# Second feed-forward on eight Trainium2 cores: down product two units behind its up product, four buffers between

## What was changed

In the second feed-forward, down(q - 2) follows up(q), and the additions to `X` follow with it. `mid_hi` and `mid_lo` hold four units, in the columns that a chunk of 256 tokens left unused, and `mid32` is doubled to hold four. The transposes of chunk 1, its hidden and gate products, and what VectorE and ScalarE do for them, come one unit later (experts 5 to 7 in place of 4 to 6); its gate and route begin in unit (1, 0) in place of (0, 7), with three route steps at a time; route rows come after up(1, 3) in place of up(1, 2). The transposes of chunk 1 go to bank 5 in place of 4. The first feed-forward keeps its lag of one and its two buffers.

```diff
-        mid32 = part_of_shared(HT, CHUNK)
+        mid32 = part_of_shared(2, HT, CHUNK)
...
-        ROUTE_AT = {(1, 0): 6, (1, 1): 1, (2, 0): 1, (2, 1): 2}
-        INPUT_BANKS = {(1, 0): (6, 7, 6), (1, 1): (4, 5, 6), (2, 0): (7, 7, 7), (2, 1): (4, 7, 6)}
+        ROUTE_AT = {(1, 0): 6, (1, 1): 1, (2, 0): 1, (2, 1): 3}
+        INPUT_BANKS = {(1, 0): (6, 7, 6), (1, 1): (4, 5, 6), (2, 0): (7, 7, 7), (2, 1): (5, 7, 6)}
+        INPUT_AT = {1: 4, 2: 5}
...
-        UNIT_BUFFERS = {1: 1, 2: 2}
+        UNIT_BUFFERS = {1: 1, 2: 4}
+        MID_BUFFERS = {1: 2, 2: 4}
+        DOWN_LAG = {1: 1, 2: 2}
+
+        def buffer_columns(n, q):
+            width = CHUNK // (MID_BUFFERS[n] // 2)
+            return slice(width * (q % (MID_BUFFERS[n] // 2)), width * (q % (MID_BUFFERS[n] // 2) + 1))
 
         def units_of(n, c, q, first, last):
-            start = width_of(n, c) * (q % UNIT_BUFFERS[n])
-            return mid32[:, first:last, start:start + width_of(n, c)]
+            if n == 1:
+                return mid32[:, 0, first:last, :]
+            return mid32[:, (q // 2) % 2, first:last, buffer_columns(n, q)]
+
+        def mid_of(mid, n, q, first, last):
+            return mid[:, (q * 2 // MID_BUFFERS[n]) % 2, first:last, buffer_columns(n, q)]
... # ffn_pe
-                    if e:
-                        down(c, e - 1)
-                    elif c:
-                        down(0, EXPERTS - 1)
+                    behind = c * EXPERTS + e - DOWN_LAG[n]
+                    if behind >= 0:
+                        down(*divmod(behind, EXPERTS))
...
-                    if c == 0 and 4 <= e <= 6:
-                        (pe_ffn_transposes, pe_ffn_hidden, pe_ffn_gate)[e - 4](pe, n, 1)
+                    if c == 0 and 0 <= e - INPUT_AT[n] <= 2:
+                        (pe_ffn_transposes, pe_ffn_hidden, pe_ffn_gate)[e - INPUT_AT[n]](pe, n, 1)
...
-            down(CH - 1, EXPERTS - 1)
+            for behind in range(CH * EXPERTS - DOWN_LAG[n], CH * EXPERTS):
+                down(*divmod(behind, EXPERTS))
... # ffn_act
-                    if (n, c, e) in ((1, 0, 7), (2, 0, 6)):
+                    if (n, c, e) == (1, 0, 7):
                         act_ffn_hidden_hi(act, n, 1)
...
-                    if q >= 2:
-                        act.wait_ge(f["dn_full"], q - 1)
+                    if q >= MID_BUFFERS[n]:
+                        act.wait_ge(f["dn_full"], q + 1 - MID_BUFFERS[n])
...
+                        if (n, c, e, k) == (2, 0, 7, 0):
+                            act_ffn_hidden_hi(act, n, 1)
...
-                    if (n, c, e) == (2, 0, 4):
+                    if (n, c, e) == (2, 0, 5):
                         act_ffn_transposed(act, 2, 1)
...
-                    if (n, c, e) in ((1, 0, EXPERTS - 1), (2, 1, 0)):
+                    if (n, c, e) in ((1, 0, EXPERTS - 1), (2, 1, 1)):
                         act_route_exp(act, n, 1)
... # ffn_dve
                         if (c, e) == (0, 7):
+                            dve_ffn_hidden_lo(dve, 2, 1)
+                        if (c, e) == (1, 0):
                             dve_ffn_gate(dve, 2, 1)
                             small = route_weights(dve, 2, 1)
-                        if (c, e) in ((0, 7), (1, 0)):
-                            pace = 4
+                        if c:
+                            pace = STEPS_TO_EXP // 4
...
-                    if (n, c, e) in (..., (2, 0, 3), (2, 1, 1)):
+                    if (n, c, e) in (..., (2, 0, 3), (2, 1, 2)):
                         finish(small)
...
-                    if (n, c, e) == (2, 0, 5):
+                    if (n, c, e) == (2, 0, 6):
                         dve_ffn_hidden(dve, 2, 1)
-                    if (n, c, e) == (2, 0, 6):
-                        dve_ffn_hidden_lo(dve, n, 1)
...
-                    if e:
-                        if (n, c, e) == (2, 1, 1):
-                            add(0, EXPERTS - 1)
-                        add(c, e - 1)
-                        if e == ROUTE_AT[n, c] + 1:
-                            add_bias(c, e)
-                    elif c and n == 1:
-                        add(0, EXPERTS - 1)
+                    behind = c * EXPERTS + e - DOWN_LAG[n]
+                    if behind >= 0:
+                        add(*divmod(behind, EXPERTS))
+                    if e == ROUTE_AT[n, c] + 1:
+                        add_bias(c, e)
```

More of the change, by code:

```diff
@@ L446, in down @@
                 s, q = e % 2, c * EXPERTS + e
+                hi, lo = mid_of(mid_hi, n, q, 0, HT), mid_of(mid_lo, n, q, 0, HT)
                 if n == 1 and c == 0:
@@ L455, in down @@
                             o, cols = bank[4 + s][:, P * t:P * (t + 1)], slice(P * t, P * (t + 1))
-                            m_h, m_l = mid_hi[:, s, ht, cols], mid_lo[:, s, ht, cols]
+                            m_h, m_l = hi[:, ht, cols], lo[:, ht, cols]
                             pe.matmul(o, m_h, w2_hi[:, e, ht, :], start=(ht == 0 and t == 0), stop=False,
@@ L538, in ffn_act @@
                 for e in range(EXPERTS):
-                    s, q = e % 2, c * EXPERTS + e
+                    q = c * EXPERTS + e
                     if n == 1 and c == 0 and e in NEXT_PIECE:
@@ L563, in ffn_act @@
                             if n == 1:
-                                act.activation(mid_hi[:, s, ht, 0:width], bank[ht][:, 0:width], ACT.Relu,
+                                act.activation(mid_of(mid_hi, n, q, ht, ht + 1)[:, 0, :], bank[ht][:, 0:width], ACT.Relu,
                                                bias=b1[:, HT * e + ht:HT * e + ht + 1]).then_inc(f["hi_act"], 1)
@@ L567, in ffn_act @@
                             act.wait_ge(f["mid32_ready"], q * HT + last)
-                            act.activation(mid_hi[:, s, first:last, 0:width], units_of(n, c, q, first, last),
+                            act.activation(mid_of(mid_hi, n, q, first, last), units_of(n, c, q, first, last),
                                            ACT.Identity).then_inc(f["hi_act"], 1)
+                        if (n, c, e, k) == (2, 0, 7, 0):
+                            act_ffn_hidden_hi(act, n, 1)
                     if (n, c, e) == (1, 0, 0):
                         act_fold_bias(act)
-                    if (n, c, e) == (2, 0, 4):
+                    if (n, c, e) == (2, 0, 5):
                         act_ffn_transposed(act, 2, 1)
@@ L649, in parts @@
             def parts(c, e, between, n_between):
[L651 to L654, removed]
+                q = c * EXPERTS + e
+                if q >= MID_BUFFERS[n]:
+                    dve.wait_ge(f["dn_full"], q + 1 - MID_BUFFERS[n])
                 for k, (first, last, hi_by, lo_by) in enumerate(PARTS[n]):
-                    hi, lo = mid_hi[:, s, first:last, 0:width], mid_lo[:, s, first:last, 0:width]
+                    hi, lo = mid_of(mid_hi, n, q, first, last), mid_of(mid_lo, n, q, first, last)
                     units = units_of(n, c, q, first, last)
@@ L682, in add_bias @@
                 dve.wait_ge(f["b2_full"], c + 1)
-                dve.wait_ge(f["added"], c * EXPERTS + e)
+                dve.wait_ge(f["added"], c * EXPERTS + e + 1 - DOWN_LAG[n])
                 dve.tensor_tensor(Xc, bank[6][:, 0:P * tiles].rearrange("p (t d) -> p t d", t=tiles), Xc,
@@ L745, in ffn_dve @@
                         dve_fold_bias_lo(dve)
-                    if (n, c, e) in ((1, 0, 1), (1, 0, 3), (1, 1, 0), (1, 1, 2), (1, 1, 7), (2, 0, 3), (2, 1, 1)):
+                    if (n, c, e) in ((1, 0, 1), (1, 0, 3), (1, 1, 0), (1, 1, 2), (1, 1, 7), (2, 0, 3), (2, 1, 2)):
                         finish(small)
@@ L758, in ffn_dve @@
                             attn_dve_project(dve, 2 * (e - 5))
-                    if e:
-                        if (n, c, e) == (2, 1, 1):
-                            add(0, EXPERTS - 1)
-                        add(c, e - 1)
-                        if e == ROUTE_AT[n, c] + 1:
-                            add_bias(c, e)
-                    elif c and n == 1:
-                        add(0, EXPERTS - 1)
+                    behind = c * EXPERTS + e - DOWN_LAG[n]
[3 more added lines that the diff above has]
+                        add_bias(c, e)
                     if (n, c) == (1, 1) and e >= 5:
                         attn_dve_project(dve, 2 * (e - 5) + 1)
-            add(CH - 1, EXPERTS - 1)
+            for behind in range(CH * EXPERTS - DOWN_LAG[n], CH * EXPERTS):
+                add(*divmod(behind, EXPERTS))
             if n == 1:
@@ L786, in ffn_pool @@
                 for e in range(EXPERTS):
-                    s, q = e % 2, c * EXPERTS + e
-                    first, last, width = *PARTS[n][0][0:2], width_of(n, c)
+                    q = c * EXPERTS + e
+                    first, last = PARTS[n][0][0:2]
                     wait_part(pool, n, "hi", q, 0)
[L790 to L793, removed]
+                    if q >= MID_BUFFERS[n]:
+                        pool.wait_ge(f["dn_full"], q + 1 - MID_BUFFERS[n])
```

(2 more changed lines are left out.)

## What the kernel has to compute

```python
def ffn(x, W_in, b_in, W_gate, b_gate, W1, b1, W2, b2, W_out, b_out):   # D = 128, D_MOE = 512, 8 experts
    t = (x @ W_in + b_in).reshape(B * S, -1)
    probs = softmax(t @ W_gate + b_gate)
    topv, topi = top_k(probs, 2)
    route = zeros_like(probs).at[rows, topi].set(topv / sum(topv))
    mid = relu(einsum('nd,edh->neh', t, W1) + b1)          # the up product
    eout = einsum('neh,ehd->ned', mid, W2) + b2            # the down product
    return einsum('ne,ned->nd', route, eout) @ W_out + b_out

x = x + 0.5 * ffn(layernorm(x))
x = x + attention(layernorm(x))
x = x + 0.5 * ffn(layernorm(x))
```

## Where the time went without the edit

| what | value |
|---|---|
| median of 3 executions | 291.82 us (291.2 to 292.24) |
| the profiled execution | 292.27 us |
| its span on the slowest core, number 2 | 290.4 us (other cores 284.3 to 289.6) |
| TensorE matmul busy, share of span | 253.2 us, 87% |
| VectorE | 230.5 us, 79% |
| ScalarE | 192.6 us, 66% |
| GpSimd | 103.1 us, 35% |
| the chain of waits by engine | PE 53%, DVE 23%, ACT 8%, issue 5%, POOL 5%, DMA 4% |

### One profiled run, no edit

The page is one execution under the profiler, slowest core; times in us unless marked ns, Lnnn a source line. Parts: engine busy times, 40 slices in busy tenths (PEclk is TensorE's granted clock), DMA queues, the critical chain, the costliest instruction groups (busy, mean ns, idle before and its releaser), DMA issues.

```text
span 290.4 us, 7646 instructions; the slowest of 8 cores (284.3 to 290.4 us)
## 1 busy us (share of the span) xinstructions
PE 253.2 (87%) x2970; PEld 187.5 (65%) x2970; DVE 230.5 (79%) x672; ACT 192.6 (66%) x367; POOL 103.1 (35%) x113
## 2 busy tenths in 40 slices
PE   0499999999999999958699798979999996897894
PEld 0175787776776567723467466747777775785794
DVE  3327999998799999997877979897789369567665
ACT  2229999888998989543555345535767776376582
POOL 6150203000031033855999724323433043133341
PEclk9999999999999999995999999979999999799999
DMA  6993000000000000000000000000000000000000
GB/s 137 227 350 139 3 3 0 2 2 0 3 2 0 3 2 0 3 0 0 2 1 3 0 2 3 2 0 3 2 2 2 3 2 0 2 1 2 20 0 20
DMA packets 3219, 6.94 MB, mean 24 GB/s; under 512 B 240, under 2 KB 1904, under 8 KB 3184
## 3 DMA queue, kind: packets, MB, share of 16 engines
q1 hardware_dynamic: 3184, 6.45, 7.8%
HBM read 6.19 MB, written 0.26 MB: 22 GB/s over the span
## 4 chain that ended last, share of the span: by engine, by line
PE 53%; DVE 23%; ACT 8%; issue 5%; POOL 5%; DMA 4%; SPq 1%; ACTq 0%; DVEq 0%
PE PS L1201 6%; PE PS L457 5%; PE PS L460 4%; PE PS L459 4%; DVE mid_lo L664 4%; DMA stage_km<-w 4%; ACT shared L561 4%; PE PS L441 4%; PE PS L442 4%; PE PS L443 4%; PE PS L1183 4%; PE PS L300 3%; PE PS L1186 3%; PE PS L1151 3%; POOL stage_km L947 2%
## 5 line engine op out<-in xcount | busy, mean ns | idle before, releaser
L561 ACT ACTIVATE shared<-PS,par 128x512 f32<-128x512 f32 (+1 forms) x128 | 72.4, 593 | 13.2 <-PE PS L443 10.8
L457 PE MATMUL PS<-weights,mid_hi 128*128 128x128 bf16 x384 | 66.8, 220 | 6.5 <-DVE mid_lo L664 4.5
L1229 ACT ACTIVATE PT<-PS 128x512 f32<-128x512 f32 x80 | 45.1, 596 | 34.4 <-PE PS L1186 19.0
L460 PE MATMUL PS<-weights,mid_lo 128*128 128x128 bf16 x384 | 66.8, 220 | 0.0
L459 PE MATMUL PS<-weights,mid_hi 128*128 128x128 bf16 x384 | 66.8, 220 | 0.0
L664 DVE TENSOR_TENSOR mid_lo<-shared,mid_hi 128x512 bf16<-128x512 f32 x80 | 57.7, 729 | 4.3 <-ACT mid_hi L564 3.8
L564 ACT ACTIVATE mid_hi<-PS,par 128x512 bf16<-128x512 f32 x64 | 46.4, 726 | 0.0
L457 PEld LDWEIGHTS PS<-weights,mid_hi 128*128 128x128 bf16 x384 | 37.7, 98 | 10.7 <-issue 7.0
L441 PE MATMUL PS<-t_hi,weights 128*128 128x512 bf16 (+1 forms) x128 | 42.3, 331 | 0.4 <-ACT shared L561 0.4
L442 PE MATMUL PS<-t_lo,weights 128*128 128x512 bf16 (+1 forms) x128 | 42.1, 329 | 0.0
L443 PE MATMUL PS<-t_hi,weights 128*128 128x512 bf16 (+1 forms) x128 | 41.9, 327 | 0.0
(11 more groups left out here) (147 smaller groups left out, 484.6 us busy)
## 6 DMA issues: line engine op xcount, KB each, us to landing
stage_km<-w SPq DMA_DIRECT2D x8, 512.0 KB, 13.0
par<-p SPq DMA_DIRECT2D x1, 904.5 KB, 12.5
X<-x SPq DMA_DIRECT2D x2, 256.0 KB, 8.1
c<-k SPq DMA_DIRECT2D x1, 297.0 KB, 4.1
out<-X SPq DMA_DIRECT2D x2, 128.0 KB, 1.8
par<-p SPq DMA_DIRECT2D x1, 236.5 KB, 6.5
```

The lines of the kernel that those rows point to most:

```text
L457: pe.matmul(o, m_h, w2_hi[:, e, ht, :], start=(ht == 0 and t == 0), stop=False, skip_group_check=True)
L460: ins = pe.matmul(o, m_l, w2_hi[:, e, ht, :], start=False, stop=(ht == HT - 1), skip_group_check=True)
L561: act.activation(units_of(n, c, q, ht, ht + 1)[:, 0, :], bank[ht][:, 0:width], ACT.Relu, bias=b1[:, HT * e + ht:HT * e + ht + 1]).then_inc ...
L1229: act.activation(PT[:, i % RING, :, :], bank[4 + i % 2].rearrange("p (j q) -> p j q", j=4), ACT.Exp).then_inc(a["exp_done"], 1)
```

## Forecast, written ahead of the run

The prediction took TensorE to bound the second feed-forward once its inputs flow, delayed by VectorE's small steps. It summed 291.8 - 5.8 + 0.8 = 286.8 us, between 284.2 and 290.0.

## Timing with the edit

Run time went up by 1.4%.

| what | before | after |
|---|---|---|
| median | 292.03 us | 295.58 us |
| ratio, 95% interval | | 1.0144 (1.012 to 1.0167) |
| the profiled execution | 292.27 us | 295.54 us |
| its span on the slowest core | 290.4 us (core 2) | 293.8 us (core 3) |
| from the last PT x vaug matmul of attention to the end, median of 8 cores | 60.2 us | 64.4 us |

The kernel became 1.4% slower. The last two lines are worked out on each core as its span less the end of its last matmul PS<-PT,vaug: in the slowest core before 290.4 - (228.99 + 1.24) = 60.2 us, after 293.8 - (227.16 + 1.24) = 65.4 us. It isolates the second feed-forward from attention, whose end lies between 224 and 230 us, by core, in both kernels.

A forecast was written before the change was run, and what follows sets the result against it.

The forecast's parts named there:

- TensorE is the bound, at 2.65 us a unit, and VectorE's steps make it wait: Second feed-forward: up products in a row start 2.65 us apart; TensorE falls behind at VectorE's small steps of chunk 1.
- The chain from exponential to route rows is as long as before: Route of chunk 1: three steps instead of four, twelfth behind its unit's second difference, chain unchanged, no gain expected.
- about 0.8 us lost there and at the first up product of chunk 1: Route and first up product of chunk 1, whose input arrives one unit later: about 0.8 us lost.
- The lag gives VectorE a whole unit more; 4.5 us of waits and slow clock go, 1.3 at the end: 5.8 us: Second feed-forward: a lag of two gives VectorE 2.65 us more before each down product; 5.8 us gained in all.
- the waits: TensorE's waits of 0.43 and 2.89 us before down products: of the first 3.3 us nearly all should go.
- the clock, for which 1.2 us were taken: Slow clock of 0.72 over 6 us behind the long wait: at most 1.7 us to gain, 1.2 taken.
- the end: After the last up product: one more down product fills TensorE's wait, and that up product stands 1.3 us earlier.
- The strongest way to the other side: 293: Turn of chunks: later input and route hold ScalarE and TensorE about 3 us each, chunk 0's waits move there; slower 0.06.

## Afterwards

### Why the prediction was wrong

**What decided it.** The kernel went from 292.03 to 295.58 us, where 286.8 was forecast, because the change also moved the input and route of the second chunk one unit later and slowed the route's steps from four to three between two VectorE instructions. That placement alone, without the lag, took 295.36 us beside 291.01 of the kernel before; the lag of two alone took 288.94. In what follows the stage is the stretch from attention's last matmul to the end, median of 8 cores: 60.2 us before and 64.4 after. The larger part is the pace: with the transposes' bank put right, going back to four steps brought the stage from 62.1 to 56.8 us, 5.3 us. Being one unit later was then no loss, as these 56.8 us are less than the 57.9 of the lag alone. The smaller part is the bank: with bank 4 for bank 5 alone the stage fell from 64.4 to 62.1 us.

**TensorE is the bound, at 2.65 us a unit, and VectorE's steps make it wait: right.** In the changed kernel undisturbed up products still start 284.55 - 281.90 = 2.65 us apart, and every large wait of TensorE is on VectorE, or on ScalarE that waits for VectorE.

**"The chain from exponential to route rows is as long as before"; about 0.8 us lost there and at the first up product of chunk 1: the main error.** I had seen that the route's twelfth step, on which ScalarE's exponential waits, would come behind the unit's second difference, and still took the chain behind it as unchanged. It was 268.68 - 265.02 = 3.66 us before and 271.92 - 265.93 = 5.99 us after. A whole row of steps moved past a point where VectorE sits and waits: ScalarE waited 3.05 us for the twelfth step, VectorE then 1.93 us for ScalarE's relus, and only then came all eight steps that follow the exponential, of which five stood ahead of that point before. TensorE's wait on the route rows was 3.11 us in place of 0.79, and the granted clock behind it 0.54 and 0.89 over 12 us in place of 1.00. Moving only the route rows a unit later, with bank 4, took the wait to 0.47 us, the clock to 1.00 and 4.8 us out of the stage. The first up product of chunk 1, which I had feared, waited 0.51 us.

**The bank of the transposes: missed altogether.** The prediction doesn't speak of it, though the diff shows bank 4 becoming 5. With a lag of two the product that directly precedes the transposes is that of unit 3, in bank 5; its addition is on VectorE's list behind all of unit 5. TensorE waited 2.57 us for it, so the 2.89 us that the lag took away came back a unit later, on five of the eight cores with a slow clock behind it. With bank 4 the wait was 0.97 us and the clock there 1.00 on every core.

**"The lag gives VectorE a whole unit more; 4.5 us of waits and slow clock go, 1.3 at the end: 5.8 us": the way right, the size not.** Alone, the lag took 2.3 us out of the stage (60.2 to 57.9). Three things show in the traces.

First, the waits: 3.3 us of them were to go, and 2.9 us stayed. The additions moved back too. VectorE adds unit q - 2 behind the parts of unit q, and a down product or a transpose that needs the same bank waits for that. Where TensorE had waited 0.43 and 2.89 us for differences, it waited in the run with the lag alone 0.66 and 2.26 us for additions.

Secondly, the clock, for which 1.2 us were taken: right in size, though not because the slow clock went. With the lag alone it still fell, on six of the eight cores, to 0.72 to 0.84 in the slowest stretch of 6 us, but these cores took 57.9 to 58.0 us for the stage and the two others 57.8, as there the first up product of the second chunk waited 1.1 us instead. Before, the two cores whose clock stayed at 1.00 took 59.0 us, the six others 59.9 to 60.8. This compares cores of one execution, and no run took the clock by itself.

Thirdly, the end gave almost nothing: from the start of the last up product's first matmul to the end of the span it is 290.4 - 282.35 = 8.05 us before and, in the changed kernel, 293.8 - 284.55 = 9.25 us. The half unit more of down product does run in that hole, as forecast. But the prediction took for the start of the last down product, 4.33 us after the up product, what was the start of its second half (286.68); its first half had run since 285.68, while the second difference was made. Now the last down product waits for an addition behind both differences and begins whole:

```profile
285.68 0.22 PE L457 MATMUL PS<-weights,mid_hi 128*128 128x128 bf16 x1 [0.67 <-POOL mid_lo L792]
286.68 0.22 PE L457 MATMUL PS<-weights,mid_hi 128*128 128x128 bf16 x1 [0.18 <-DVE mid_lo L664]
```

```profile
289.32 0.23 PE L470 MATMUL PS<-weights,mid_hi 128*128 128x128 bf16 x1 [0.78 <-DVE X L688]
```

(Before, core 2, and after, core 3.) So the 1.3 us saved ahead of it were spent again but for 0.1. What is left of the 2.3 us is not taken apart, and how far the new buffers, apart from the lag, matter was not tried.

**"The strongest way to the other side: 293": right in kind, too small.** It named the later input and the route holding TensorE, 3 us each, and it had a chance of 6%. The outcome was 2.6 us beyond it. It had no term for the clock, of which the two dips took at most 5.2 us (stretches of 6 us at 0.83, 0.88, 0.54 and 0.89, slowest core), against at most 1.7 us before (6 us at 0.72), and none for the bank.

**The clock.** Behind waits of 2.57 and 3.11 us TensorE ran on the slowest core in part at the lower of its two levels, 1.2 instead of 2.4 GHz: up products 0.21 us apart in place of 0.11. The Trainium skill, "TensorE: Matmul & The Clock Gate", "What's actually happening", says that "the default state is throttled, and activity releases the throttle"; by that rule a wait costs its own length and then the slow time until work has released it. The trace agrees: removing 2.6 us of wait on the route rows gave 4.8 us of stage.

### What to carry to other kernels

A deeper lag moves the consumer of a result and also what stands behind it in the other engine's list: ask for every buffer that something else borrows (here a bank for two transposes) who frees it now, and where in that engine's order. When small steps are spread between large ones, what counts is which large instruction the step that hands over to another engine falls in front of; count the steps to that point and past it, and don't price them by their durations alone. And time the two halves of such a change apart: here one was worth -0.8% and the other +1.5%. Then compare their sum with the whole: here it fell short by 2.5 us of the stage (61.9 against 64.4), most of it the wait for the bank, which only both together bring about.

### What the runs showed of the hardware

A route step with two inputs of 16 elements, 0.17 to 0.18 us as a rule, took 0.93 to 1.18 us in the traces of these kernels where it started while GpSimd's difference ran, and ended about with it. On core 3 of the changed kernel, VectorE's and GpSimd's instructions:

```profile
262.43 1.02 DVE L642 SCALAR_TENSOR_TENSOR rtmp<-oh,logits 128x16 f32<-128x16 f32 x1
...
262.22 1.20 POOL L804 TENSOR_TENSOR mid_lo<-shared,mid_hi 128x512 bf16<-128x512 f32 x1 [1.49 <-ACT mid_hi L581]
269.71 1.40 POOL L804 TENSOR_TENSOR mid_lo<-shared,mid_hi 128x512 bf16<-128x512 f32 x1 [0.97 <-ACT mid_hi L581]
```

The first pair ends at 263.4 us. A second step, after the exponential, ran from 270.02 for 1.12 us, to 271.1 us, where GpSimd's second difference ends too. With four steps that second step fell outside GpSimd's difference and took 0.17 us, so by subtraction nearly 1 us of the 3.11 us wait is this meeting; no run took it away by itself. The Trainium skill, "SBUF — State Buffer", "SBUF: two separate sides", says that a VectorE instruction with two SBUF inputs and a GpSimd instruction that reads SBUF hold the shared ports exclusively, one blocking the other until it is done; the trace agrees with it here.

The same wait does not cost every core the clock. In one execution of each kernel TensorE's wait was the same on all eight cores to 0.02 us, yet the granted clock fell on some and stayed at 1.00 on the others: on six of eight behind 2.26 us (lag alone), on five behind 2.57 us (the changed kernel), on six behind 2.89 us (the kernel before). Behind the 3.11 us on the route rows it fell on all eight. So a clock read on one core doesn't stand for the chip; and what a dip costs depends on what waits next. Before, the cores with one took 59.9 to 60.8 us for the stage and those without 59.0; in the changed kernel it was 64.2 to 65.4 against 62.9 to 63.5, with the lag alone 57.9 to 58.0 against 57.8.
